# A two-layer graph attention kernel: the matrix units of layer 1 in one list, and node loads five deep

## The chip, the cores and the metric

The kernel runs on one core of a Trainium2 chip. The metric is device microseconds (us) of the whole launch, the median of a few runs. The engines have short names in the profile: PE is TensorE, ACT is ScalarE, DVE is VectorE, POOL is GpSimd, SP is SyncE, which here only issues DMAs. PEld is PE's weight load.

## What is computed

A graph of 50,000 nodes (64 features each) and 25,000 edges, sorted by destination. First comes an MLP block on normalised nodes and summed edge attributes; then a block of two graph attention layers. The change touches only the first attention layer, of which this is the core (`n_nodes` self-loops are appended to the edges first):

```python
def _gat_layer(x, src, dst, n_nodes, W, a_src, a_dst, b):
    h = x @ W
    alpha_s = h @ a_src
    alpha_d = h @ a_dst
    e = jax.nn.leaky_relu(alpha_s[src] + alpha_d[dst], NEG_SLOPE)
    m = jax.ops.segment_max(e, dst, num_segments=n_nodes)
    w = jnp.exp(e - m[dst])
    z = jax.ops.segment_sum(w, dst, num_segments=n_nodes)
    alpha = w / (z[dst] + 1e-16)
    out = jax.ops.segment_sum(alpha[:, None] * h[src], dst, num_segments=n_nodes)
    return out + b
...
h = _gat_layer(x, src, dst, n_nodes, W1, a_src1, a_dst1, b1)
h = jax.nn.relu(h)
out = _gat_layer(h, src, dst, n_nodes, W2, a_src2, a_dst2, b2)
```

## The kernel before

The two attention layers are one function, `layers`. Edges lie as 196 columns of 128 partitions, cut into five **parts** of 48, 48, 48, 32 and 20 columns (`PARTS`), here called part 0 to part 4. A node that no edge points to needs only the matrix work; a node with edges needs the softmax over them first, and its result stands in a column of its last edge.

In layer 1 (index 0 in the code) four engines work at once, each through its own program, held together by semaphores:

- POOL gathers the source row of every edge into tile `F`, one indirect DMA per column (L1258), 196 of them in order of the columns. When all of layer 1 is stored it gathers again for layer 2 (L1276).
- DVE does `part(0, k)` for k = 0 to 4. The dot products of the part's own rows `S` come first (L1461, L1463), then the wait for the part's gathered rows, the cast of L1481, the dot products on `F`, leaky ReLU, running maxima and differences (to L1506). Then it needs ACT: L1508 waits for the exponentials. After it come a wide multiplication (L1509), 65 scans (L1514), small operations, and three wide ones (L1528, L1530, L1532); the last one sets `merged`. Then the next part begins.
- PE, ACT and SP do the **matrix units**. A unit is 8 rows per partition: 49 node units, 25 edge units (6, 6, 6, 4, 3 by part) and at the end one `lead` unit. A unit goes through three steps on both PE and ACT: `turn` (PE transposes, ACT copies, L1383), `hidden` (PE matmul, ACT ReLU, L1390) and `linear` (PE matmul, ACT copies out, L1405). They are software-pipelined: step s does turn of unit s, hidden of unit s-1, linear of unit s-2. Edge units wait for `merged` of their part, node units for their load from DRAM (L1202).
- Between groups of units, ACT does `weights(0, k)`: the two exponentials of part k (L1420, L1422), which wait for DVE's differences.

What sets the order is a plan written out by hand: a first group of 9 node units; then, for each part k, the exponentials of part k, and behind them a group with part k's edge units and 10 node units. Part 4 has its 3 edge units alone. Each group is run to its end with the pipeline drained (`run`), on PE and on ACT, before the next thing begins. As ACT is in order, the exponentials of part k+1 come only after all units of part k's group.

SP goes through the units in the same order: for a node unit it issues the load of the unit three further on (`NB = 3` buffers), then waits until the unit's `linear` is out and stores it; at a part's first edge unit it first stores `merged_rows` (L1222), which the `lead` chain reads back. After part 4, `leads(0)` on DVE joins segments that cross partitions: it needs all `merged_rows` stored and gathered, an exponential from ACT's `joins` (L1426, after its last edge unit), then a `lead` unit goes through PE and ACT and is stored. With that stored, POOL starts layer 2.

Of the kernel before, what the change touches and what calls it, by code (L numbers as in the profile page):

```python
# [13 lines left out]
P = 128  # L14
# [6 lines left out]
D = 64  # L21
# [1079 lines left out]
def layers(nc, con, W):  # L1101
# [3 lines left out]
    with ExitStack() as ctx:  # L1105
        tmp = Mem(nc, ctx, "layers")
        NP = len(PARTS)
        NB = 3
        NO = 2
# [34 lines left out]
        node_in, lin_in, rest_in = ([sem(f"{n}{k}") for k in range(NB)] for n in ("node_in", "lin_in", "rest_in"))  # L1144
# [23 lines left out]
        assert sum(u[0] == "node" for g in plan for u in g) == CHUNKS  # L1168
        number = {u: i for i, u in enumerate(u for g in plan for u in g)}
# [22 lines left out]
        edge_units = sum(u[0] == "edge" for g in plan for u in g)  # L1192
# [4 lines left out]
        def _(sp):  # L1197
            def load(i):
                if i >= NB:
                    sp.wait_ge(turned, number[("node", i - NB)] + 1)  # L1200
                parts, view = node_view(W["tab1"], i, WIDE)
                sp.dma_start(dh[0:parts, i % NB], view[:, :, 0:D]).then_inc(node_in[i % NB], 16)  # L1202

            for i in range(NB):
                load(i)
# [3 lines left out]
            for group in plan:  # L1209
                for u in group:  # L1210
                    if u[0] == "node":
                        if u[1] + NB < CHUNKS:
                            load(u[1] + NB)
                        sp.wait_ge(lin_out, number[u] + 1)
                        parts, view = node_view(W["tab2"], u[1], ROW)
                        sp.dma_start(view, lin[0:parts, u[1] % NO]).then_inc(table_saved[u[1] % NO], 16)
                    elif u[0] == "edge":
                        k = part_of(u)
                        if u[1] == STARTS[k]:
                            cols = slice(STARTS[k], STARTS[k + 1])  # L1220
                            sp.wait_ge(merged, k + 1)
                            sp.dma_start(merged_view[:, cols, :], F[:, cols, :]).then_inc(merged_saved, 16)  # L1222
                        sp.wait_ge(lin_out, number[u] + 1)
                        cols = slice(u[1], u[1] + 2 * pairs_of(u))
                        sp.dma_start(edge_rows[:, cols, :], S[:, cols, 0:ROW]).then_inc(edge_saved, 16)
                    else:
                        sp.wait_ge(lin_out, number[u] + 1)
                        sp.dma_start(W["tab2"][N + E2:TAB2_ROWS, :], lead2[:]).then_inc(lead_saved, 16)
# [69 lines left out]
        def _(pe):  # L1298
            def turn(u):
                i = number[u]  # L1300
                n = pairs_of(u)
                if u[0] == "node":
                    pe.wait_ge(node_in[u[1] % NB], 16 * (u[1] // NB + 1))
# [6 lines left out]
                for a in range(n):  # L1310
# [4 lines left out]
                    else:  # L1315
                        rows = dh[:, u[1] % NB, 2 * a:2 * a + 2] if u[0] == "node" else pair[:]
# [22 lines left out]
            def run(units):  # L1339
                for s in range(len(units) + 2):  # L1340
                    if s < len(units):
                        turn(units[s])
# [20 lines left out]
            for k, group in enumerate(plan[:-2]):  # L1363
                run(group)
# [316 lines left out]
```

## Time and profile before

| | us |
|---|---|
| median of 3 runs | 2023.67 |
| the runs | 2025.39, 2023.67, 2013.06 |
| the profiled execution | 2012.0, its span 2010.2 |
| layer 1 in that span | about 938 to 1411 |
| layer 2 in that span | about 1411 to the end |

| engine | busy us in the span | share |
|---|---|---|
| PE | 762.0 | 38% |
| DVE | 1032.5 | 51% |
| ACT | 615.5 | 31% |
| POOL | 1224.5 | 61% |

Outside the span the profiled execution has 1.8 us. Busy shares over the whole span mix stages with different limits; for this change the stretch from 938 to 1411 is the one to look at, and in it what each engine waits for. A timeline row has the start and the duration in us, the instruction, and in brackets the time that its engine sat idle before it and what released it. A row "x2" or "x32" merges that many records.

### The profile page before, as it was taken

How to read it: one execution, taken by the hardware profiler on the slowest of the kernel's cores; microseconds unless marked ns; L12 is line 12 of the kernel's file. 1: busy time of each engine (PE TensorE's matmuls, PEld its weight loads, DVE VectorE, ACT ScalarE, POOL GpSimd, SP SyncE). 2: the span in 40 equal slices, each digit the busy share in tenths (PEclk: the TensorE clock that was granted, in tenths of full speed). 3: DMA queues.
4: the chain of work that ended last, by engine and by line, in shares of the span. 5: the costliest groups of instructions: out<-in, count | busy, mean ns of one | idle time of the engine just before them, and what ended most of it. 6: DMA issues, size and time to landing. Idle time of an engine off the chain costs nothing.

```text
span 2010.2 us, 22240 instructions
## 1 busy us (share of the span) xinstructions
PE 762.0 (38%) x5773; PEld 487.9 (24%) x5773; DVE 1032.5 (51%) x2519; ACT 615.5 (31%) x1780; POOL 1224.5 (61%) x1019
## 2 busy tenths in 40 slices
PE   0144555453788888871326354463000000000000
PEld 0133444342344444430215233342000000000000
DVE  0356676776567676651292837334364866740000
ACT  0145555553566666650214232242000000000000
POOL 1057888887177743314787878000787878477776
PEclk9966666666899999995668687787555555555555
DMA  3886777775599876635827374452807266400000
GB/s 98 330 270 137 153 164 146 163 161 102 171 277 268 277 236 210 219 113 169 269 76 139 90 144 82 106 102 58 245 17 214 51 183 168 152 31 18 17 18 15
DMA packets 302149, 294.57 MB, mean 147 GB/s; under 512 B 186586, under 2 KB 227876, under 8 KB 300412
## 3 DMA queue, kind: packets, MB, share of 16 engines
q1 hardware_dynamic: 207394, 151.78, 27.0%
q10 hardware_dynamic: 41242, 104.35, 14.7%
q0 software_dynamic: 53440, 37.62, 12.6%
q8 instruction: 26, 0.43, 0.1%
q14 instruction: 47, 0.39, 0.1%
HBM read 143.98 MB, written 151.82 MB: 147 GB/s over the span
## 4 chain that ended last, share of the span: by engine, by line
POOL 21%; DVE 9%; DMA 7%; PE 7%; issue 7%; ACT 1%; POOLq 0%; SPq 0%; DVEq 0%; ACTq 0%
POOL out_dram L1287 9%; POOL F_layers L1276 9%; DMA dh_layers<-node_table 4%; DVE F_layers L1514 4%; PE ps_h_layers L1325 3%; POOL F_layers L1258 2%; PE ps_t_layers L1335 2%; DMA out_dram<-oout_layers 2%; PE ps_n_layers L1313 2%; PE ps_n_layers L1317 1%; DVE F_layers L1528 1%; DVE F_layers L1532 1%; DVE F_layers L1509 1%; DVE S_layers L1530 1%; DMA dx_layers<-node_table 1%
## 5 line engine op out<-in xcount | busy, mean ns | idle before, releaser
L846 POOL DMA_INDIRECT agg_tables<-tot_agg,idx_agg x196 | 313.0, 1597 | 160.1 <-DVE idx_agg L663 84.1
L1041 POOL DMA_INDIRECT ring_mlp<-node_table,dtile_dense x196 | 198.3, 1012 | 232.9 <-issue 185.8
L1276 POOL DMA_INDIRECT F_layers<-node_table,idx_layers x196 | 247.9, 1265 | 74.5 <-issue 59.1
L1258 POOL DMA_INDIRECT F_layers<-node_table,src_all x196 | 253.9, 1296 | 59.8 <-issue 59.8
L1287 POOL DMA_INDIRECT out_dram<-S_layers,rowidx_all x196 | 198.2, 1011 | 81.5 <-issue 62.1
L1066 PE MATMUL ps_h_mlp<-hxT_mlp,w_dense 128*128 128x512 f32 x392 | 191.6, 612 | 4.2 <-ACT hid_mlp L935 4.2
L761 PE MATMUL ps_n_agg<-lo_agg,hi_agg 128*128 128x392 bf16 x196 | 67.3, 493 | 213.6 <-DVE lo_agg L706 213.6
L935 ACT ACTIVATE hid_mlp<-ps_h_mlp,hbias_dense 128x512 f32<-128x512 f32 x196 | 124.6, 681 | 33.9 <-PE ps_h_mlp L1066 28.6
L1383 ACT COPY gT_layers<-ps_n_layers 128x512 f32<-128x512 f32 (+1 forms) x75 | 43.5, 581 | 294.2 <-PE ps_n_layers L1313 151.4
L1352 PE MATMUL ps_m_layers<-ident_all,m_layers 128*128 128x128 f32 x4 | 1.2, 387 | 345.6 <-DVE m_layers L1497 345.6
L821 ACT ACTIVATE square_agg<-xs_agg,negmean_dense 128x64 f32<-128x64 f32 x392 | 130.6, 337 | 0.0
L777 PE MATMUL ps_t_agg<-part_agg,eq_agg 128*128 128x64 bf16 x2352 | 123.0, 233 | 0.0
L777 PEld LDWEIGHTS ps_t_agg<-part_agg,eq_agg 128*128 128x128 bf16 x2352 | 117.1, 125 | 0.0
L1096 PE MATMUL ps_y_mlp<-hid_mlp,w_dense 128*64 128x512 f32 x392 | 95.7, 606 | 47.7 <-ACT hid_mlp L935 47.7
L1420 ACT ACTIVATE sc_layers<-sc_layers 128x96 f32<-128x96 f32 (+2 forms) x10 | 2.7, 269 | 350.2 <-DVE sc_layers L1502 350.2
L1514 DVE TENSOR_TENSOR_SCAN F_layers<-sc_layers,last_layers,F_layers 128x48 f32<-128x48 f32 (+2 forms) x520 | 104.1, 279 | 0.3
L678 DVE TENSOR_SCALAR eq_agg<-krow_agg,srckey_early 128x512 bf16<-128x512 uint16 x196 | 95.9, 530 | 14.0 <-issue 9.2
L1562 DVE TENSOR_TENSOR sm_layers<-lead_layers 128x1 f32<-128x1 f32 x1 | 0.2, 159 | 196.2 <-DMA lead_layers<-merged_rows,leadat_all 196.2
L993 DVE TENSOR_TENSOR row_mlp<-ps_o_mlp,xt_mlp 128x512 f32<-128x512 f32 x49 | 34.0, 693 | 123.4 <-PE ps_o_mlp L1085 117.6
L1335 PEld LDWEIGHTS ps_t_layers<-bd_all,hT_layers 128*128 128x128 f32 x590 | 82.9, 201 | 38.1 <-issue 36.9
L1066 PEld LDWEIGHTS ps_h_mlp<-hxT_mlp,w_dense 128*128 128x128 f32 x392 | 67.1, 191 | 91.3 <-issue 51.9
L1313 PE MATMUL ps_n_layers<-ident_all,F_layers 128*64 128x128 f32 x392 | 33.6, 333 | 146.0 <-DVE F_layers L1532 146.0
(264 smaller groups left out, 1888.6 us busy)
## 6 DMA issues: line engine op xcount, KB each, us to landing
agg_tables<-zero_early ACTq DMA_DIRECT2D x48, 544.0 KB, 6.5
node_table<-zero_early SPq DMA_DIRECT2D x48, 528.0 KB
node_table<-row_mlp ACTq DMA_DIRECT2D x48, 528.0 KB
ag_mlp<-agg_tables ACTq DMA_DIRECT2D x48, 512.0 KB, 4.5
own_rows<-ring_mlp SPq DMA_DIRECT2D x49, 264.0 KB, 5.2
node_table<-lin_layers SPq DMA_DIRECT2D x48, 264.0 KB, 2.6
lin_layers<-node_table SPq DMA_DIRECT2D x48, 264.0 KB, 3.9
xs_agg<-in_x_dram SPq DMA_DIRECT2D x48, 256.0 KB, 3.0
```

Source lines behind the costliest of these rows:

```text
L678: nc.vector.tensor_scalar(eq[:, b, j], krow[:, b].rearrange("p (m i) -> p i m", i=GT), con["srckey"][:, bass.ds(g * GT + j, 1)], None, ALU ...
L777: mm = nc.tensor.matmul(ps_t[b][:, i, 0:D], eq[:, b, j, i], part[:, b, v, j], start=(j == 0 and v == 0), stop=(j == GT - 1 and v == 2))
L821: ins = nc.scalar.activation(square[:, b, j], xs[:, b, j], ACT.Square, bias=con["negmean"][:, bass.ds(g * J + j, 1)], accum_out=con["rstd" ...
L846: nc.gpsimd.indirect_dma_start(out=W["sums"], out_offset=bass.IndirectOffsetOnAxis(ap=idx[:, b, i:i + 1], axis=0), in_=tot[:, b, i], in_of ...
L935: nc.scalar.activation(hid[:, r % 2, m, n * 512:n * 512 + 512], ps_h[m][:], ACT.Relu, bias=con["hbias"][:, m:m + 1]).then_inc(hid_out, 1)
L1041: nc.gpsimd.indirect_dma_start(out=ring[:, slot, i, :], out_offset=None, in_=W["tab1"], in_offset=bass.IndirectOffsetOnAxis(ap=con["dtile" ...
L1066: nc.tensor.matmul(ps_h[m][:], con["w1"][:, m * P:m * P + P], hxT[:, r % 2, n * 512:n * 512 + 512], start=True, stop=True).then_inc(hid_do ...
L1258: nc.gpsimd.indirect_dma_start(out=F[:, c, :], out_offset=None, in_=halves, in_offset=bass.IndirectOffsetOnAxis(ap=con["src2"][:, c:c + 1] ...
L1276: nc.gpsimd.indirect_dma_start(out=F[:, c, :], out_offset=None, in_=W["tab2"], in_offset=bass.IndirectOffsetOnAxis(ap=idx2[:, c:c + 1], ax ...
L1287: nc.gpsimd.indirect_dma_start(out=W["out"], out_offset=bass.IndirectOffsetOnAxis(ap=con["rowidx"][:, c:c + 1], axis=0), in_=S[:, c, 0:D], ...
L1335: mm = nc.tensor.matmul(ps_t[i % 2][:, a, 0:2 * ROW], hT[:, i % 2, a * P:a * P + P], con["bd2"][:], start=True, stop=True)
L1514: ins = nc.vector.tensor_tensor_scan(F[:, cols, f], v[5], F[:, cols, f], last[:, f:f + 1] if k else 0.0, ALU.mult, ALU.add)
```

## The change

Three things change, all in layer 1.

1. All matrix units but `lead` stand in one list, `units`, and go through the three-step pipeline without being drained in between. `lead` follows alone.
2. The exponentials of part k are at fixed steps of that list: before steps 16, 26, 40, 54 and 67. The list is 16 node units; 10 node units; part 0's 6 edge units and 8 node units; part 1's and 8; part 2's and 7; and then part 3's 4 edge units and part 4's 3. So the exponentials of part k+1 stand on ACT ahead of the edge units of part k.
3. Node loads are five deep (`NH = 5`) instead of three. `dx`, a tile of layer 2, now shares the memory of `dh`.

The code of `turn`, `hidden` and `linear` is as it was but for the buffer numbers. The diff, cut:

```diff
         NB = 3
+        NH = 5
...
-        dh = tmp.sb("dh", [P, NB, J, D])
+        dh = tmp.sb("dh", [P, NH, J, D])
         lin = tmp.sb("lin", [P, NB, J, ROW])
-        dx = tmp.sb("dx", [P, NB, J, D])
+        dx = dh[:, 0:NB]
...
-        before = 9
-        plan = [[("node", i) for i in range(before)]]
-        for k in range(NP):
-            units = [("edge", c) for c in range(STARTS[k], STARTS[k + 1], UNIT)]
-            if k < NP - 1:
-                share = (CHUNKS - before) // (NP - 1)
-                units += [("node", before + k * share + i) for i in range(share)]
-            plan.append(units)
-        plan.append([("lead", 0)])
...
+        edges = [[("edge", c) for c in range(STARTS[k], STARTS[k + 1], UNIT)] for k in range(NP)]
+        shares_of = (16, 10, 8, 8, 7)
+        units, weights_at, taken = [], {}, 0
+        for k, share in enumerate(shares_of):
+            units += (edges[k - 2] if k >= 2 else []) + [("node", i) for i in range(taken, taken + share)]
+            taken += share
+            weights_at[len(units)] = k
+        assert taken == CHUNKS
+        units += edges[NP - 2]
+        tail_at = len(units)
+        units += edges[NP - 1]
...
-            for k, group in enumerate(plan[:-2]):
-                run(group)
             first = joins(0)
+            for s in range(len(units) + 2):
+                if s == tail_at:
+                    next(first)
+                if s < len(units):
+                    turn(units[s])
+                if 0 <= s - 1 < len(units):
+                    hidden(units[s - 1])
+                if 0 <= s - 2:
+                    linear(units[s - 2])
             next(first)
-            run(plan[-2])
-            next(first)
-            run(plan[-1])
+            for stage in (turn, hidden, linear):
+                stage(("lead", 0))
...
-            run(plan[0])
-            for k in range(NP):
-                weights(0, k)
-                run(plan[1 + k])
+            for s in range(len(units) + 2):
+                if s in weights_at:
+                    weights(0, weights_at[s])
+                if s < len(units):
+                    turn(units[s])
+                if 0 <= s - 1 < len(units):
+                    hidden(units[s - 1])
+                if 0 <= s - 2:
+                    linear(units[s - 2])
```

Where it moves things, first on ACT, around the exponentials of part 4 (`128x2x20`). Before, they stand behind the last node unit of part 3's group, and right behind them are part 4's edge units:

```order
L1390 ACTIVATE hT_layers<-ps_h_layers,gb1col_all 128x512
L1405 COPY lin_layers<-ps_t_layers 128x528 x2
L1420 ACTIVATE sc_layers<-sc_layers 128x2x20
L1422 ACTIVATE sc_layers<-sc_layers 128x2x20
L1383 COPY gT_layers<-ps_n_layers 128x512 x2
L1390 ACTIVATE hT_layers<-ps_h_layers,gb1col_all 128x512
L1383 COPY gT_layers<-ps_n_layers 128x256
```

In the changed kernel (whose lines are numbered otherwise: L1410 and L1412 are the exponentials) they stand in the middle of the list, with part 3's edge units behind them, the first of which comes out at `S_layers`:

```order
L1389 ACTIVATE hT_layers<-ps_h_layers,gb1col_all 128x512
L1404 COPY lin_layers<-ps_t_layers 128x528
L1410 ACTIVATE sc_layers<-sc_layers 128x2x20
L1412 ACTIVATE sc_layers<-sc_layers 128x2x20
L1382 COPY gT_layers<-ps_n_layers 128x512
L1389 ACTIVATE hT_layers<-ps_h_layers,gb1col_all 128x512
L1404 COPY lin_layers<-ps_t_layers 128x528
```

What moved past the exponentials is part 3's group of edge units; the copies are no longer doubled, as nothing is drained.

Then on SP, around the last store of `merged_rows` (`128x1320`, part 4). Before, node stores are what stands ahead of it, and part 4's edge stores follow:

```order
L1216 DMA node_table<-lin_layers 128x528 x3
L1216 DMA node_table<-lin_layers 106x528
L1222 DMA merged_rows<-F_layers 128x1320
L1225 DMA node_table<-S_layers 128x8x66 x2
L1225 DMA node_table<-S_layers 128x4x66
L1228 DMA node_table<-lead_layers 128x66
```

In the changed kernel part 3's four edge stores stand between its own `merged_rows` and part 4's:

```order
L1218 DMA node_table<-lin_layers 106x528
L1224 DMA merged_rows<-F_layers 128x2112
L1227 DMA node_table<-S_layers 128x8x66 x4
L1224 DMA merged_rows<-F_layers 128x1320
L1227 DMA node_table<-S_layers 128x8x66 x2
L1227 DMA node_table<-S_layers 128x4x66
```

Part 4's `merged_rows` moved behind the stores of part 3's last edge units, each of which waits for its unit's `linear` on ACT.

Last on PE, where part 4's edge units begin. Before, two of them are turned at once, after the join's first matmul (`ps_m_layers<-ident_all,m_layers`) and an empty pipeline:

```order
L1335 MATMUL ps_t_layers<-bd_all,hT_layers 128x132 x8
L1352 MATMUL ps_m_layers<-ident_all,m_layers 128x128
L1313 MATMUL ps_n_layers<-ident_all,F_layers 64x128 x16
L1325 MATMUL ps_h_layers<-gT_layers,gw1blk_all 128x512
```

In the changed kernel the first turn of part 4 stands ahead of `hidden` and `linear` of part 3's last units:

```order
L1337 MATMUL ps_t_layers<-bd_all,hT_layers 128x132 x4
L1345 MATMUL ps_m_layers<-ident_all,m_layers 128x128
L1315 MATMUL ps_n_layers<-ident_all,F_layers 64x128 x8
L1327 MATMUL ps_h_layers<-gT_layers,gw1blk_all 128x512
L1337 MATMUL ps_t_layers<-bd_all,hT_layers 128x132 x4
```

So two units of part 3 are still in the pipeline when PE stops to wait for part 4.

## Rows read from the trace of the kernel before

**Rows 1.** The page's first line.

```profile
span 2010.2 us, 22240 instructions
```

**Rows 2.** Waits of DVE, 936 to 1415 us: total us, times, longest.

```profile
DVE sc_layers L1508 <- ACT sc_layers L1420: 115.2, 4, 48.8
DVE idx_layers L1481 <- DMA F_layers<-node_table,src_all: 91.3, 3, 38.5
```

**Rows 3.** Timeline, DVE: start us, us, instruction, [idle before, releaser].

```profile
1105.82 0.21 DVE L1508 TENSOR_TENSOR sc_layers<-sc_layers,same_all 128x48 f32<-128x48 f32 x1 [6.09 <-ACT sc_layers L1420]
1198.40 0.21 DVE L1508 TENSOR_TENSOR sc_layers<-sc_layers,same_all 128x48 f32<-128x48 f32 x1 [18.38 <-ACT sc_layers L1420]
1288.69 0.19 DVE L1508 TENSOR_TENSOR sc_layers<-sc_layers,same_all 128x32 f32<-128x32 f32 x1 [41.85 <-ACT sc_layers L1420]
1373.17 0.18 DVE L1508 TENSOR_TENSOR sc_layers<-sc_layers,same_all 128x20 f32<-128x20 f32 x1 [48.83 <-ACT sc_layers L1420]
```

**Rows 4.** The timeline, DVE: landmarks of parts 2, 3 and 4.

```profile
1170.14 0.27 DVE L1481 CAST idx_layers<-F_layers 128x48 int32<-128x48 f32 x1 [19.07 <-DMA F_layers<-node_table,src_all]
1229.07 1.75 DVE L1461 TENSOR_TENSOR prod_layers<-S_layers,arow_all 128x1536 f32<-128x1536 f32 x1
1239.34 0.19 DVE L1481 CAST idx_layers<-F_layers 128x32 int32<-128x32 f32 x1
1312.67 1.48 DVE L1461 TENSOR_TENSOR prod_layers<-S_layers,arow_all 128x1280 f32<-128x1280 f32 x1
1318.97 0.18 DVE L1481 CAST idx_layers<-F_layers 128x20 int32<-128x20 f32 x1
1390.90 1.49 DVE L1532 TENSOR_TENSOR F_layers<-F_layers,S_layers 128x1280 f32<-128x1280 f32 x1
```

**Rows 5.** Timeline, ACT: first loads, edge units, node units.

```profile
980.97 0.59 ACT L1383 COPY gT_layers<-ps_n_layers 128x512 f32<-128x512 f32 x1 [30.71 <-PE ps_n_layers L1317]
1048.63 0.59 ACT L1383 COPY gT_layers<-ps_n_layers 128x512 f32<-128x512 f32 x1 [0.40 <-PE ps_n_layers L1313]
1051.61 0.59 ACT L1383 COPY gT_layers<-ps_n_layers 128x512 f32<-128x512 f32 x1 [0.43 <-PE ps_n_layers L1313]
1060.01 0.59 ACT L1383 COPY gT_layers<-ps_n_layers 128x512 f32<-128x512 f32 x1
1062.21 0.59 ACT L1383 COPY gT_layers<-ps_n_layers 128x512 f32<-128x512 f32 x1
```

**Rows 6.** Waits of PE, 936 to 1415 us, and one chain piece.

```profile
PE ps_n_layers L1317 <- DMA dh_layers<-node_table: 136.9, 22, 36.5
1158.56 8.92 DMA dh_layers<-node_table
```

**Rows 7.** Timeline, POOL: gathers beside DVE's scans and wide operations.

```profile
1113.20 1.02 POOL L1258 DMA_INDIRECT F_layers<-node_table,src_all  x1 [0.31 <-issue]
1163.92 0.94 POOL L1258 DMA_INDIRECT F_layers<-node_table,src_all  x1 [0.30 <-issue]
1208.20 9.21 POOL L1258 DMA_INDIRECT F_layers<-node_table,src_all  x1 [0.30 <-issue]
1217.71 0.96 POOL L1258 DMA_INDIRECT F_layers<-node_table,src_all  x1 [0.30 <-issue]
1223.49 3.09 POOL L1258 DMA_INDIRECT F_layers<-node_table,src_all  x1 [0.30 <-issue]
```

**Rows 8.** Timelines of SP, PE, DVE, POOL: part 4 merged to layer 2.

```profile
1392.42 0.35 SPq L1222 DMA_DIRECT2D merged_rows<-F_layers  x1
1392.44 3.55 PE L1313 MATMUL ps_n_layers<-ident_all,F_layers 128*64 128x128 f32 x32 [20.29 <-DVE F_layers L1532]
1398.72 0.16 DVE L1566 TENSOR_TENSOR sm_layers<-sm_layers,lead_layers 128x1 f32<-128x1 f32 x1 [5.16 <-DMA lead_layers<-merged_rows,leadat_all]
1402.62 0.29 DVE L1568 TENSOR_TENSOR val_layers<-val_layers,joins_all 128x128 f32<-128x128 f32 x1 [3.74 <-ACT val_layers L1426]
1411.71 0.95 POOL L1276 DMA_INDIRECT F_layers<-node_table,idx_layers  x1 [15.07 <-DMA node_table<-lead_layers]
```

More of the change, by code:

```diff
@@ L1191, in layers @@
         own_view = W["own_rows"].rearrange("(p c) f -> p c f", p=P)
-        edge_units = sum(u[0] == "edge" for g in plan for u in g)
+        edge_units = sum(len(e) for e in edges)
         share2 = CHUNKS // (NP - 1)
@@ L1198, in load @@
             def load(i):
-                if i >= NB:
-                    sp.wait_ge(turned, number[("node", i - NB)] + 1)
+                if i >= NH:
+                    sp.wait_ge(turned, number[("node", i - NH)] + 1)
                 parts, view = node_view(W["tab1"], i, WIDE)
-                sp.dma_start(dh[0:parts, i % NB], view[:, :, 0:D]).then_inc(node_in[i % NB], 16)
-            for i in range(NB):
+                sp.dma_start(dh[0:parts, i % NH], view[:, :, 0:D]).then_inc(node_in[i % NH], 16)
+            for i in range(NH):
                 load(i)
@@ L1208, in _ @@
                 sp.dma_start(S[:, cols, :], own_view[:, cols, :]).then_inc(own_in[k], 16)
[L1209 to L1228, printed above, removed]
@@ L1315, in turn @@
                     else:
-                        rows = dh[:, u[1] % NB, 2 * a:2 * a + 2] if u[0] == "node" else pair[:]
+                        rows = dh[:, u[1] % NH, 2 * a:2 * a + 2] if u[0] == "node" else pair[:]
                         mm = nc.tensor.transpose(ps_n[i % 2][:, a, :], rows.rearrange("p j c -> p (j c)"), con["ident"][:])
@@ L1337, in linear @@
                 mm.then_inc(lin_done, 1)
[L1339 to L1342, printed above, removed]
-                    if 0 <= s - 1 < len(units):
-                        hidden(units[s - 1])
-                    if 0 <= s - 2 < len(units):
-                        linear(units[s - 2])
             def joins(layer):
@@ L1406, in linear @@
                                ps_t[i % 2][:, 0:n, 0:2 * ROW].rearrange("p a (v c) -> p a v c", v=2)).then_inc(lin_out, 1)
-            def run(units):
-                for s in range(len(units) + 2):
-                    if s < len(units):
-                        turn(units[s])
-                    if 0 <= s - 1 < len(units):
-                        hidden(units[s - 1])
-                    if 0 <= s - 2 < len(units):
-                        linear(units[s - 2])
             def weights(layer, k):
@@ L1430, in joins @@
                 nc.scalar.activation(sm[:, 3:5 + layer], sm[:, 0:2 + layer], ACT.Exp).then_inc(join_act, 1)
-            run(plan[0])
-            for k in range(NP):
-                weights(0, k)
-                run(plan[1 + k])
+            for s in range(len(units) + 2):
[7 more added lines that the diff above has]
+                    linear(units[s - 2])
             joins(0)
-            run(plan[-1])
+            for stage in (turn, hidden, linear):
+                stage(("lead", 0))
             for k in range(NP):
```

27 lines of the change are left out of this document (23 added, 4 removed).

## The prediction

> **What bounds the kernel now.** I read the chain of work that ended last first: between 938 and 1411 us it goes through DVE's work on a part, then PE's edge units, then node loads, and back to DVE. It does not go through POOL's gathers except for the first part. The waits of DVE say why. In this stretch DVE waits 91.3 us for gathered rows, but also 115.2 us, in four waits, at L1508 for the exponentials of ACT [rows 2]. The timeline shows the four one by one: 6.09, 18.38, 41.85 and 48.83 us, for parts 1 to 4 [rows 3]. ACT isn't slow at an exponential; it has one group of units to finish first, and that group could start only after DVE merged the part before. So DVE, then matrix units, then DVE, in turn. For parts 3 and 4 the gathered rows had landed long before: their casts have no idle time ahead of them [rows 4].
>
> **The exponentials ahead of the edge units.** I rebuild DVE's time line with the waits for ACT gone. Times are those of this profile.
>
> Part 0 stays: its exponentials are due at about 1014.5, when the rows have come, and a delay would be taken up by DVE's wait for part 1's rows (one of the three that make 91.3 us [rows 2]).
>
> Part 1: rows have come as before; the wait of 6.09 goes, and DVE then waits that much longer for part 2's rows. Gain on the end so far 0.
>
> Part 2: cast at 1170.14 [rows 4], which was set by POOL (last gather of the part issued at 1163.92 [rows 7]) and stays. L1508 comes at 1198.40 - 18.38 = 1180.0, and all behind it 18.4 earlier: the next part's dot products start at 1229.07 - 18.4 = 1210.7 instead of 1229.07 and take 1239.34 - 1229.07 = 10.3 to the cast [rows 3, 4]. So DVE is ready for part 3's rows at 1221.0.
>
> Will they be there? This is the next thing that is late. Part 3's 32 gathers took from 1163.92 to 1217.71, 53.8 us [rows 7]; at one per 1.25 us (0.94 and 0.31 of issue) they need 40, so 13.8 were stalls, 8.3 of them in a single gather of 9.21 us beside the scans of part 2. DVE's wide operations, three of which now fall inside this stretch, cost a gather 3.09 each [rows 7], 2.15 more, so 6.4. Without such a long gather: 1163.9 + 40 + 5.5 + 6.4 = 1216; with it 1224. About 4 to 6 us of landing and waking on top (1163.92 to 1170.14 is 6.2, the gather itself in it). I take the cast at 1223, 2 us after DVE is ready.
>
> Part 3: from the cast to the wait is 1288.69 - 41.85 - 1239.34 = 7.5 us, and from L1508 to the next part's start 1312.67 - 1288.69 = 24.0 [rows 3, 4]. So the wait is reached at 1230.5, and DVE is through with part 3 at 1230.8 + 24.0 = 1254.8. Part 4: 6.3 to the cast (1318.97 - 1312.67), 5.4 to the wait (1373.17 - 48.83 - 1318.97): the exponentials are due at 1266.5.
>
> Is ACT there? After part 3's exponentials at 1230.8 it has 13 units to step through. Edge units went by at 1051.61 - 1048.63 = 2.98 us each, node units that had their data at 2.20 [rows 5]. I add 3 us for PE starting out of a wait: two turns took 3.55 us there [rows 8]. That makes 3 + 6 x 2.98 + 7 x 2.20 = 36.3, so 1267.1: a tie. I allow 2 us of delay. The stretches ahead of part 2 and part 3 have 77 and 51 us for 14 units (38.5), so nothing waits there.
>
> L1508 of part 4 then stands at 1269, not 1373.17. Part 4 is merged 19.2 later (1390.90 + 1.49 - 1373.17), at 1288.2 instead of 1392.4 [rows 3, 4]. **Gain 104.2 us.**
>
> **Five buffers.** A node load issued behind the edge stores took 8.92 us, and PE waits 136.9 us in 22 waits for loads, 36.5 and about 30 of them at the start, where the loads of `S` fill the queue and ACT sees no data until 980.97 [rows 5, 6]. With three buffers a load is asked for less than two steps before its unit, with five almost four, at 2.20 us a step 8.8 us. So the waits nearly go. Taken alone this shortens ACT's groups; with the exponentials moved it is what makes the tie at part 4 a tie. I give it no term of its own: its absence is a rival below. Two more loads ahead of `S` delay `S` by 2 us or so, hidden, as DVE waits for part 0's rows long after.
>
> **The undrained tail.** This is the cost. SP stores part 4's `merged_rows` at 1392.42, at once [rows 8]. Now two stores of part 3's units stand ahead, which need `linear` of units that are still in the pipeline; they move only after PE has turned part 4's first and second unit. Out of a wait PE takes 1.8 for one turn; with `hidden` and `linear` I put the first `linear` at 6 us after the merge, the second at 9, SP's `merged_rows` at 10. Before, the lead row landed 6.3 us after the store (1398.72 - 1392.42); behind a 264 KB store I take 7.7, so 17.7 instead of 6.3. But before, the chain waited for ACT until 1402.62 in any case, 10.2 after the merge [rows 8]. **Loss 17.7 - 10.2 = 7.5 us.** ACT's own end of units, about 3 us later with two units more, is hidden below that; it is also the lower bound of the loss. The upper is 14, if the stores queue behind each other.
>
> From L1568 to layer 2 nothing changes: 1411.71 - 1402.62 = 9.1. Layer 2 starts at 1288.2 + 17.7 + 9.1 = 1315 instead of 1411.7, and the rest has the same instructions. `dx` in `dh`'s memory costs nothing, since layer 1's turns are long done when layer 2 loads.
>
> **The sum.** 2012.0 - 104.2 + 7.5 = 1915.3 us for an execution like the profiled one (span 2010.2 [rows 1] and 1.8 around it). Two of the three runs before lie about 12 us above it, one at 1 us; for the median of a few runs I add half of that, 6, and say 1921.
>
> **A rule weighed.** On one row the gather of 9.21 us sat beside the scans of part 2, while beside the scans of part 1 gathers took 1.02 [rows 7]. If the scans did not hold a gather, the sum is as above. If every part's scans held one, part 3's rows come 8 us later, and part 4's up to 8 more. The Trainium skill (SBUF — State Buffer, "SBUF: two separate sides") says that a VectorE operation with two SBUF inputs can take the port pair it shares with GpSimd for the whole instruction, and the other fully blocks. The 3.09 us beside the wide operations agrees; the 1.02 us beside scans, which also have two inputs, does not agree with a block over all the scans. By the rule in its strict form the sum would be 1929 to 1937. So it is a rival, with a small chance.
>
> **The rivals.** (A) POOL's gathers are held in the scans of part 2 or 3, as once in the two scan stretches of rows 7: +8 to +16, so 1929 to 1937. The gathers then are the bound through part 3. Chance 0.17. (B) The node loads stay late, as DMA queues are denser in a shorter stretch: ACT's 13 units ahead of part 4's exponentials take 3 + 17.9 + 8.9 for the first load, + 7 x 3.3 (the pace of node units with waits, half again 2.20) = 53, so 1284 instead of 1269: 1936. For it: the row of 8.92. Against: only two loads remain to be issued in that stretch. Chance 0.17. (C) Slower: 16 node units now stand ahead of the first exponentials, and they can begin in earnest only at 980.97 [rows 5]. Each of the 11 that lack data then would have to take (1014.5 + 34 + 97 - 981) / 11 = 15 us to eat both DVE's 34 us of slack at part 1 (part of the 91.3) and the gain of 97. Below about 6 us each it costs nothing. If the loads were to crawl behind `S` at 18 us each, the time would be 2045. The chain's load of 8.92 speaks against it. Chance 0.02. (D) The waits for ACT merely turn into waits for gathered rows, because denser stores slow POOL's gathers, which end 85 us after part 2's last one. It would have to hold DVE until about 1373 at part 4, time within 1% of before, say 2010. Against it: the casts of parts 3 and 4 waited for nothing. Chance 0.03. The forecast has 0.61.
>
> **How the numbers follow.** The predicted time is 1921. The low end has no 2 us at the tie, 3 instead of 7.5 at the tail, and the profiled run's level instead of the median's: 1909, and 5 for what the landing and restart estimates may be off, 1904. The high end takes in B and A with its full 16 and the level of the slower runs: 1945. Less than 0.2 is outside. About 1% is what a measurement of this kernel can tell from no change. Faster by over 1%: forecast, A and B, 0.95; within 1%: D, 0.03; slower: C, 0.02.
>
> **What would show it.** Right: DVE's waits for ACT (L1508 before) fall from 115.2 to a few us; DVE waits a few us for part 3's rows; part 4 is merged near 1288; between that and the first gather of layer 2 there are about 27 us, not 19, with the wait for the lead row as the largest, and SP's last `merged_rows` about 10 us behind the merge; PE's waits for node loads after 981 nearly gone. Wrong: a wait of over 10 us at L1508 for part 4 (B), a gather of 8 to 10 us beside scans (A), the first exponentials after 1048 (C), or long idle time at the casts of parts 3 and 4 (D). If the tail stays at 19 us, the loss that I give to the undrained list isn't there.

## The result, and the profile after

| | us |
|---|---|
| before, median (2013.06 to 2025.39) | 2022.01 |
| changed, median of 4 runs (1933.05 to 1951.27) | 1940.48 |
| ratio of changed to before | 0.9626, interval 0.9588 to 0.9663 |
| forecast | 1921, 1904 to 1945 |
| the profiled execution of the changed kernel | 1951.27, span 1949.2 |

The change makes the kernel 3.7% faster; I had forecast 5.1% (1921 / 2023.67). By its ratio the time that answers to the 2023.67 of the prediction is 0.9626 x 2023.67 = 1948, 3 us above the range. The ratio on record is not the quotient of the two medians, which is 0.9597 and would put the time at 1942, inside the range; so by the number it is a near miss, and what counts is which steps of the working came out. The direction was right, and about a quarter of the gain is missing. The profiled execution is the slowest of the four, so its sum is wrong by more than the median's: 1951.3 against 1915.3, 36 us. That makes the missing time easy to find.

The waits of DVE in layer 1 of the changed kernel (us in total, times, longest) answer to [rows 2]. The exponentials' wait, which was 115.2 us in four, is 7.4 us in one; the wait for gathered rows has grown from 91.3 to 113.5; and the wait for the lead row, 5.16 before [rows 8], is 20.2.

```profile
DVE idx_layers L1477 <- DMA F_layers<-node_table,src_all: 113.5, 4, 36.4
DVE sm_layers L1562 <- DMA lead_layers<-merged_rows,leadat_all: 20.2, 1, 20.2
DVE sc_layers L1504 <- ACT sc_layers L1410: 7.4, 1, 7.4
```

DVE's timeline in the same execution gives the landmarks to set beside [rows 3, 4]. L1477 is the cast (L1481 before), L1504 the first instruction behind the exponentials (L1508 before), L1528 the one that merges a part (L1532 before).

```profile
1098.22 0.20 DVE L1504 TENSOR_TENSOR sc_layers<-sc_layers,same_all 128x48 f32<-128x48 f32 x1
1174.99 0.20 DVE L1477 CAST idx_layers<-F_layers 128x48 int32<-128x48 f32 x1 [31.60 <-DMA F_layers<-node_table,src_all]
1184.73 0.20 DVE L1504 TENSOR_TENSOR sc_layers<-sc_layers,same_all 128x48 f32<-128x48 f32 x1
1239.49 0.26 DVE L1477 CAST idx_layers<-F_layers 128x32 int32<-128x32 f32 x1 [13.88 <-DMA F_layers<-node_table,src_all]
1277.36 0.18 DVE L1477 CAST idx_layers<-F_layers 128x20 int32<-128x20 f32 x1
1290.15 0.18 DVE L1504 TENSOR_TENSOR sc_layers<-sc_layers,same_all 128x20 f32<-128x20 f32 x1 [7.41 <-ACT sc_layers L1410]
1307.90 1.50 DVE L1528 TENSOR_TENSOR F_layers<-F_layers,S_layers 128x1280 f32<-128x1280 f32 x1
1330.75 0.16 DVE L1562 TENSOR_TENSOR sm_layers<-sm_layers,lead_layers 128x1 f32<-128x1 f32 x1 [20.18 <-DMA lead_layers<-merged_rows,leadat_all]
```

Two things are to be seen. At parts 1 and 2 there is nothing in brackets at L1504: ACT was waiting for DVE. And the casts of parts 2 and 3 come late, at 1175.0 and 1239.5, where I had 1170.1 and 1223, with DVE idle ahead of them for rows that POOL had not gathered yet.

POOL's timeline says why. L1260 is the gather of source rows (L1258 before), L1278 that of layer 2.

```profile
1102.93 0.96 POOL L1260 DMA_INDIRECT F_layers<-node_table,src_all  x1 [0.31 <-issue]
1104.20 13.03 POOL L1260 DMA_INDIRECT F_layers<-node_table,src_all  x1 [0.30 <-issue]
1190.71 13.01 POOL L1260 DMA_INDIRECT F_layers<-node_table,src_all  x1 [0.31 <-issue]
1237.02 0.96 POOL L1260 DMA_INDIRECT F_layers<-node_table,src_all  x1 [0.30 <-issue]
1340.33 0.94 POOL L1278 DMA_INDIRECT F_layers<-node_table,idx_layers  x1 [15.47 <-DMA node_table<-lead_layers]
1498.15 12.96 POOL L1278 DMA_INDIRECT F_layers<-node_table,idx_layers  x1 [0.30 <-issue]
1589.94 8.98 POOL L1278 DMA_INDIRECT F_layers<-node_table,idx_layers  x1 [0.30 <-issue]
```

The scans of part 2 on DVE, in the same execution:

```profile
1188.61 14.29 DVE L1510 TENSOR_TENSOR_SCAN F_layers<-sc_layers,last_layers,F_layers 128x48 f32<-128x48 f32 x65
```

A gather beside the scans of part 1 took 13.03 us, and one beside those of part 2 13.01, where before part 1 had none and part 2 one of 9.21 [rows 7]. The second began 2.1 us into its scans and ended 0.8 us after the last of them (1203.72 and 1202.90). Layer 2 has two more, of 12.96 and 8.98 us, beside the scans of its parts 1 and 2, where the kernel before had none of over 4 us. The last gather of part 3 was issued at 1237.0; I had allowed 1216.

### The profile page after: what moved, and what is told of

The parts are those of the page before. It is cut to its first block, busy times and chain, and to the rows that moved or that the text cites. A ratio compares the mean times of both kernels' runs of the same rounds, so it can differ in the third digit from the quotient of the medians.

```text
span 1949.2 us, 22240 instructions
## 1 busy us (share of the span) xinstructions
PE 762.6 (39%) x5773; PEld 489.8 (25%) x5773; DVE 1031.5 (53%) x2519; ACT 611.2 (31%) x1780; POOL 1259.3 (65%) x1019
## 4 chain that ended last, share of the span: by engine, by line
POOL 32%; issue 9%; DMA 4%; DVE 4%; PE 2%; POOLq 0%; ACT 0%; SPq 0%; DVEq 0%; ACTq 0%
POOL F_layers L1260 12%; POOL F_layers L1278 10%; POOL out_dram L1289 10%; DMA out_dram<-oout_layers 2%; DMA dh_layers<-node_table 1%; DVE F_layers L1510 1%; PE ps_h_layers L1327 1%; PE ps_t_layers L1337 1%; PE ps_n_layers L1315 0%; DMA lead_layers<-merged_rows,leadat_all 0%; DMA merged_rows<-F_layers 0%; POOLq L1289 0%; DVE oout_layers L1542 0%; DVE F_layers L1524 0%; DVE F_layers L1528 0%
## 5 line engine op out<-in xcount | busy, mean ns | idle before, releaser
L1278 POOL DMA_INDIRECT F_layers<-node_table,idx_layers x196 | 266.9, 1362 | 74.9 <-issue 59.4
L1260 POOL DMA_INDIRECT F_layers<-node_table,src_all x196 | 267.8, 1367 | 59.7 <-issue 59.7
L1410 ACT ACTIVATE sc_layers<-sc_layers 128x96 f32<-128x96 f32 (+2 forms) x10 | 2.7, 268 | 480.0 <-DVE sc_layers L1498 480.0
L1327 PE MATMUL ps_h_layers<-gT_layers,gw1blk_all 128*128 128x512 f32 (+1 forms) x150 | 89.8, 684 | 119.9 <-ACT hT_layers L1389 119.5
L993 DVE TENSOR_TENSOR row_mlp<-ps_o_mlp,xt_mlp 128x512 f32<-128x512 f32 x49 | 33.9, 692 | 125.3 <-PE ps_o_mlp L1085 119.7
```

Of the source, the lines that this page charges most:

```text
L1260: nc.gpsimd.indirect_dma_start(out=F[:, c, :], out_offset=None, in_=halves, in_offset=bass.IndirectOffsetOnAxis(ap=con["src2"][:, c:c + 1] ...
L1278: nc.gpsimd.indirect_dma_start(out=F[:, c, :], out_offset=None, in_=W["tab2"], in_offset=bass.IndirectOffsetOnAxis(ap=idx2[:, c:c + 1], ax ...
L1327: nc.tensor.matmul(ps_h[:, 0:n * P], con["gw1blk"][:], gT[:, i % 2, 0:n * P], start=True, stop=True).then_inc(hid_done, 1)
```

## Where the missing 36 us are

| step | forecast | measured | later by |
|---|---|---|---|
| cast of part 2 | 1170.1 | 1175.0 | 4.9 |
| cast of part 3 | 1223 | 1239.5 | 16.5 |
| part 4 merged | 1288.2 | 1309.4 | 21.2 |
| first gather of layer 2 | 1315 | 1340.3 | 25.3 |
| layer 2 | 598.5 long | 608.9 long | 10.4 |

"Measured" is the start of a row, and for the merge 1307.90 + 1.50. 608.9 is 1949.2 - 1340.33. The first 16.5 is gathers, the next 4.7 mostly ACT's wait at part 4 (7.4 instead of the 2 allowed), the next 4.1 the tail, and the 10.4 in layer 2 goes with the two long gathers there. This execution is the worst of the four. The changed kernel profiled once more (`x12_change_again`, below), in an execution of 1937.25, has the same steps later by 11.6 at part 3's cast, another 3.1 at the merge, another 5.5 at the first gather of layer 2 and 1.8 in layer 2, 22 us in all: there too gathers are the largest item.

These are the theories for the experiments. **Held**: DVE's scans are issued one behind the other with no wait, and a gather of POOL can be caught beside them and then waits until they end; before, layer 1 didn't feel it, as ACT held DVE later anyway. Its rival: **traffic**, the denser stores and loads of a shorter layer 1 slow the gathers. **Order** against **depth**: which part of the change brings the gain. **Tail**: what the pipeline left undrained costs at part 4.

## Experiments: which part of the change brings the gain

`x1_depth_only` is the kernel before with five load buffers, the order untouched:

```diff
         NB = 3
+        NH = 5
...
-        dh = tmp.sb("dh", [P, NB, J, D])
+        dh = tmp.sb("dh", [P, NH, J, D])
...
```

> The kernel before with nothing but the node loads five deep (and dx in dh's memory). Theory 1 (order): the gain of the change is mostly the exponentials moved ahead; depth alone shortens each group of 10 node units by the load waits in it (one of about 8 us, four of about 2), some 16 us, of which parts 2, 3 and 4 each give back theirs: waits of DVE for ACT 18 -> 2, 42 -> 26, 49 -> 33, so 1975 to 1985, and DVE still waits over 50 us for ACT. Theory 2 (depth): depth is nearly the whole gain; 1940 to 1950.

Measured: 1975.89, ratio 0.9771 (0.9736 to 0.9807). DVE's waits for ACT:

```profile
DVE idx_layers L1483 <- DMA F_layers<-node_table,src_all: 104.2, 4, 35.3
DVE sc_layers L1510 <- ACT sc_layers L1422: 57.2, 3, 34.8
```

So depth alone brings 2.3%, by halving the waits for ACT (115.2 to 57.2, within a few us of what was expected), but cannot take them away.

`x2_list_three` is the changed kernel with three load buffers:

```diff
-        NH = 5
+        NH = 3
```

> The changed kernel with node loads three deep. Theory 1 (order): ACT had 58, 44 and 21 us to spare ahead of the exponentials of parts 1 to 3 and was late only at part 4; with three buffers it is some 10 to 15 us later there, so 1950 to 1955. Theory 2 (depth): 1990 or more. A third reading, that the list needs both, would show as a wait at part 3 as well and 1965 to 1975.

Measured: 1952.3, ratio 0.9678 (0.9642 to 0.9715).

```profile
DVE idx_layers L1477 <- DMA F_layers<-node_table,src_all: 82.8, 4, 38.3
DVE sc_layers L1504 <- ACT sc_layers L1410: 34.7, 2, 17.9
```

The order alone brings 3.2%. What five buffers bring on top of it is less sure: 0.5 points by the changed kernel's first ratio (0.9626, the intervals overlap), 0.9 by its second (0.9585, below). Theory "order" holds: the two parts work on the same waits, so their gains don't add. One thing I had not expected is where ACT was late: at part 4 (17.9), but also 16.8 at part 0, behind the 16 node units that now stand ahead of its exponentials. DVE had slack there, as the prediction says of part 0. And in this execution no gather beside the scans of parts 1 and 2 in layer 1 was held for over 4 us, and the cast of part 3 came as early as this:

```profile
1220.17 0.19 DVE L1477 CAST idx_layers<-F_layers 128x32 int32<-128x32 f32 x1 [3.84 <-DMA F_layers<-node_table,src_all]
```

## Experiments: what holds the gathers

`x4_scan_gaps` lets DVE wait for its own result after every fifth of the 65 scans. This works on the layer 2 scans as well:

```diff
                 for f in range(D + 1):
                     ins = nc.vector.tensor_tensor_scan(F[:, cols, f], v[5], F[:, cols, f],
                                                        last[:, f:f + 1] if k else 0.0, ALU.mult, ALU.add)
+                    if f % 5 == 4 and f < D:
+                        link(ins)
```

> The changed kernel, with DVE waiting for its own result after every fifth scan of L1510 (13 such waits in a part, both layers). Theory A (held): the scans issued back to back never let a gather of POOL in once it is held; a short gap every 1.1 us lets one through. The longest gather beside the scans falls from 13 us to under 3, the gathers of layer 1 end some 20 us earlier, and with layer 2 the kernel is 15 to 35 us faster: 1905 to 1925. Theory B (chance or DMA): the long gathers come from queue traffic and not from the scans; they stay, and the time is 0 to 10 us longer for the waits: 1940 to 1950.

Measured: 1904.19 (1902.89 to 1907.74), ratio 0.943 (0.9399 to 0.9461). A second series ran it beside the changed kernel (`x11_gaps_again`):

> The changed kernel with a gap after every fifth scan, again, on the chip of this call: 28 to 38 us below the changed kernel beside it, spread under 6 us, no gather over 5 us.

Measured: 1908.47, ratio 0.9483 (0.9459 to 0.9506), 24 us below the changed kernel beside it, a little less than expected. The groups by line, POOL, of the changed kernel first (gathers of layer 2 and of layer 1: x, busy us, mean ns, idle before):

```profile
L1278 POOL DMA_INDIRECT F_layers<-node_table,idx_layers x196 | 266.9, 1362 | 74.9 <-issue 59.4 <-DMA node_table<-lead_layers 15.5
L1260 POOL DMA_INDIRECT F_layers<-node_table,src_all x196 | 267.8, 1367 | 59.7 <-issue 59.7
```

and with gaps:

```profile
L1260 POOL DMA_INDIRECT F_layers<-node_table,src_all x196 | 233.9, 1193 | 59.7 <-issue 59.7
L1278 POOL DMA_INDIRECT F_layers<-node_table,idx_layers x196 | 233.5, 1191 | 75.6 <-issue 59.4 <-DMA node_table<-lead_layers 16.2
```

With gaps 33.9 and 33.4 us are gone from POOL's two series of gathers, and no gather lasts over 4 us. What that costs DVE is seen in one row, the scans of part 1, which took 14.31 us without gaps:

```profile
1095.62 15.93 DVE L1510 TENSOR_TENSOR_SCAN F_layers<-sc_layers,last_layers,F_layers 128x48 f32<-128x48 f32 x65
```

1.6 us of DVE a part buy back up to 13 us of POOL. From 1016 us to the cast of part 3 the DMA engines moved 124 GB/s with gaps and 110 without, so the traffic is denser while the gathers are faster, and "traffic" falls. The spread of the runs shrinks too, from 18 us to 5, as it would if the chance of a held gather were gone.

`x10_sparse_gaps` has four gaps in the 65 scans (`f % 16 == 15`).

> The changed kernel with only four gaps in the 65 scans, after every sixteenth. If a held gather gets through at the next gap and not before, the longest gathers beside scans with a carried column last about 16 x 0.22 = 3.5 us, and beside part 0's 16 x 0.16 = 2.6; the time lies between the kernel without gaps and that with thirteen, about 1915. If one gap is enough to free POOL for the rest of the stretch, the time equals that with thirteen gaps.

Measured: 1922.0, ratio 0.9551 (0.9527 to 0.9575), above the 1915 expected and between the kernels with 13 gaps and with none in the same series (0.9483 and 0.9585). POOL's timeline beside the scans of part 0, which DVE runs from 1018.54 to 1029.47:

```profile
1019.38 2.60 POOL L1260 DMA_INDIRECT F_layers<-node_table,src_all  x1 [0.30 <-issue]
1022.29 2.37 POOL L1260 DMA_INDIRECT F_layers<-node_table,src_all  x1 [0.30 <-issue]
1024.96 2.36 POOL L1260 DMA_INDIRECT F_layers<-node_table,src_all  x1 [0.30 <-issue]
1027.63 2.36 POOL L1260 DMA_INDIRECT F_layers<-node_table,src_all  x1 [0.30 <-issue]
1030.29 0.96 POOL L1260 DMA_INDIRECT F_layers<-node_table,src_all  x1 [0.30 <-issue]
```

These rows show the mechanism best. Where one gather lasted 10.37 us before, there are now four, each let through at a gap: they end 2.67 us apart, which is 16 scans at 10.35 / 65 = 0.16 us and the gap. A held gather gets through at the next gap, and the next one is held again. Beside the scans of parts 1 and 2 it doesn't show like this: no gather that began there took over 2.31 us, and the 3.5 expected was not seen.

Was this in the kernel before as well? `x8_before_gaps` puts the same 13 gaps into it.

> The kernel before with the same gaps after every fifth scan. This tells whether the change itself made the held gathers costly. Theory A (exposed): before, layer 1 was held by ACT in parts 3 and 4, so held gathers there were hidden; gaps bring only what layer 2 gains, 5 to 15 us: 2007 to 2017, and the wait for ACT stays near 115 us. Theory B (same in both): gaps bring as much as in the changed kernel, 36 us: 1985.

Measured: 2013.96 beside 2012.78, ratio 1.0001 (0.9984 to 1.0018): no gain at all, less than the 5 us that were the least I had expected of "exposed", and far from the 36 of its rival. Its waits of DVE:

```profile
DVE sc_layers L1508 <- ACT sc_layers L1420: 150.4, 4, 50.0
DVE idx_layers L1481 <- DMA F_layers<-node_table,src_all: 60.0, 2, 38.4
```

The gathers come earlier, the wait for them falls from 91.3 to 60.0, and the wait for ACT takes all of it and rises from 115.2 to 150.4. So the held gathers were in the kernel before, hidden behind ACT, and the change laid them bare. In layer 2 the gaps bring 6 us (598.5 to 592.7). Layer 1 is longer for them: layer 2 begins at 1425.6, not 1411.7. The longer scans, in a chain where DVE and ACT take turns, account for about 5 x 1.6 = 8 us of these 14. The profiled execution is also the slowest of the ten, 6 us above their median (2020.15 and 2013.96); whether that is the rest stays open.

How often is a gather caught? `x12_change_again` is the changed kernel once more.

> The changed kernel again, so that the three others of this call can be set beside it on one chip, and for one more profile of its gathers. If the first profile is typical, at least two of the four scan stretches with a carried column (parts 1 and 2 of both layers) hold a gather for over 8 us, and the span is 1930 to 1950. If it was the exception, none or one does.

Measured: 1932.67, ratio 0.9585 (0.9551 to 0.9618). Its gathers of over 5 us in layer 1:

```profile
1021.55 10.37 POOL L1260 DMA_INDIRECT F_layers<-node_table,src_all  x1 [0.30 <-issue]
1112.53 5.97 POOL L1260 DMA_INDIRECT F_layers<-node_table,src_all  x1 [0.30 <-issue]
1185.78 13.03 POOL L1260 DMA_INDIRECT F_layers<-node_table,src_all  x1 [0.30 <-issue]
```

In part 0 the scans start from the constant 0.0; from part 1 on each starts from a column carried over from the part before (`last_layers` in the rows). Only one of the four stretches with a carried column held a gather for over 8 us, and one more for 6, less than I had expected of it. Over the six profiled executions of kernels without gaps, the scans of part 0 (no carried column) held a gather for 10.3 to 10.4 us in 12 of 12 stretches, and those of parts 1 and 2 held one for over 5 us in 13 of 24: 1 of 4 before, 4 of 4 in the first profile of the changed kernel, 2 of 4 in its second. Of these 25 held gathers 24 end 0.81 to 0.83 us after the last scan, and one 0.44: whatever their start, they end with the scans. But beside the scans of part 3 in layer 1, which also carry a column and are 32 columns wide instead of 48, none was held: in the four profiles where gathers were still running there, all nine that began beside the scans took 1.02 us at most. So the first profile was an unlucky one. What decides whether a gather slips through in a stretch with a carried column stays open, and so does why none was held at part 3.

## Experiments: the tail, and ACT at part 4

SP's timeline of the changed kernel at the end of layer 1:

```profile
1296.27 0.35 SPq L1224 DMA_DIRECT2D merged_rows<-F_layers  x1
1298.95 19.09 SPq L1227 DMA_DIRECT2D node_table<-S_layers  x4
1318.08 0.58 SPq L1224 DMA_DIRECT2D merged_rows<-F_layers  x1
1320.22 3.12 SPq L1227 DMA_DIRECT2D node_table<-S_layers  x3
```

The four stores of part 3's edge units reach from 1298.95 to 1318.04, as the last two wait for units held in the pipeline. Part 4's `merged_rows` follows at 1318.08, 8.7 us after the merge at 1309.4. From the merge to the first gather of layer 2 it takes 30.9 us, against 19.3 before.

`x3_drain_last` drains the pipeline ahead of part 4's edge units, on PE and on ACT:

```diff
-            for s in range(len(units) + 2):
-                if s == tail_at:
-                    next(first)
...
+            run(units[:tail_at])
+            next(first)
+            run(units[tail_at:])
...
```

> The changed kernel, with the pipeline drained ahead of part 4's edge units on PE and ACT, so that part 3's stores and part 4's merged_rows are not held behind part 4's turns. If the undrained list costs what the trace shows in the tail (30.9 us from part 4 merged to the first gather of layer 2, against 19.3 before), the tail is back at about 20 and the kernel 10 us faster: 1930. If the tail is long for another reason (queue traffic), it stays near 31 and the time at 1940.

Measured: 1929.45, ratio 0.9534 (0.9494 to 0.9574). Part 4's `merged_rows` is now issued at the merge, but the lead row still comes late:

```profile
1292.99 9.02 SPq L1227 DMA_DIRECT2D node_table<-S_layers  x4
1302.83 2.75 SPq L1224 DMA_DIRECT2D merged_rows<-F_layers  x1
```

```profile
1318.72 0.16 DVE L1565 TENSOR_TENSOR sm_layers<-sm_layers,lead_layers 128x1 f32<-128x1 f32 x1 [14.75 <-DMA lead_layers<-merged_rows,leadat_all]
```

15.9 us from the store to the lead row, not 6.3: stores of part 3 end right ahead of it, and the issue of `merged_rows` itself takes 2.75 us where it took 0.35 [rows 8]. The tail is 25.7 us. So draining brings back 5 us here. The other 6 I put down to queue traffic; here that rests only on the stores ending so late. The kernel is some 1% faster, which is more than the 5 us of one profile; what of that is luck with held gathers can't be told (its profile has one in parts 1 and 2 of layer 1, not two).

With the luck taken out by gaps, three kernels ran side by side in one series: `x5_gaps_three_out`, `x6_gaps_all_drained` and `x7_gaps_drain_last`. The kernel before took 2012.78 in it, not the 2021.94 of the series before, so the times expected are best read as ratios to 2022: 1900 is 0.940. In the first, node units have three output buffers instead of two:

```diff
...
-                sp.dma_start(view, lin[0:parts, u[1] % NO]).then_inc(table_saved[u[1] % NO], 16)
+                sp.dma_start(view, lin[0:parts, u[1] % NL]).then_inc(table_saved[u[1] % NL], 16)
...
```

> The changed kernel with scan gaps and three output buffers for node units instead of two. If ACT is late at part 4 (6.5 us of wait in the run with gaps) because its copies wait for stores to land, that wait falls to about 2 and the time to about 1900. If the stores are slow because the queue is full, the third buffer fills too and the time stays within 2 us of 1904.

Its reason is seen in the changed kernel: ACT waits for its output buffers until their stores have landed, 46.9 us in six waits, 30.6 of them in the first one, behind the loads of `S`. Two more stand right ahead of part 4's exponentials.

```profile
ACT lin_layers L1404 <- DMA node_table<-lin_layers: 46.9, 6, 30.6
```

```profile
1279.56 0.60 ACT L1404 COPY lin_layers<-ps_t_layers 128x528 f32<-128x528 f32 x1 [3.37 <-DMA node_table<-lin_layers]
1285.94 0.60 ACT L1404 COPY lin_layers<-ps_t_layers 128x528 f32<-128x528 f32 x1 [3.62 <-DMA node_table<-lin_layers]
1289.88 0.24 ACT L1410 ACTIVATE sc_layers<-sc_layers 128x40 f32<-128x40 f32 x1
```

Those 7.0 us are about as much as DVE's wait of 7.41. Measured with three buffers: 1901.28, ratio 0.9447 (0.9431 to 0.9462), not separable from the kernels with gaps alone (0.943 and 0.9483). The waits for output buffers are gone from ACT's list, and its longest is now for the turns of node units:

```profile
ACT gT_layers L1384 <- PE ps_n_layers L1321: 87.7, 12, 33.1
```

In the changed kernel these were 38.4 us in eight. Between the exponentials of part 3 and of part 4 they are 6.1 us, in two waits, while PE waits 5.8 for the loads of those units. DVE's wait at part 4 is 4.2 us, not the 2 expected, and it was 6.5 and 4.3 in the two profiles with gaps alone. So late loads stood right behind the full output buffers; to take away the first of the two alone brought little.

> The changed kernel with scan gaps, exponentials at the same places of the list, but the pipeline drained at each of them and ahead of part 4's edge units. Theory 1 (the order is what counts): draining costs ACT 2 to 3 us a time, and ACT has time to spare but at part 4: 1900 to 1905, as the tail is shortened too. Theory 2 (the undrained pipeline counts): 1915 or more.

`x6_gaps_all_drained` cuts the list at every set of exponentials and at part 4: the pipeline is empty at each cut.

```diff
...
+            cuts = [0] + sorted(weights_at) + [tail_at]
+            for a, b in zip(cuts, cuts[1:]):
+                run(units[a:b])
+            next(first)
+            run(units[tail_at:])
...
```

Measured: 1893.66, ratio 0.9399 (0.9381 to 0.9417), at the low end of what was expected (1900 to 1905 is 0.940 to 0.942).

> The changed kernel with scan gaps and the pipeline drained only ahead of part 4's edge units. The tail from part 4 merged to the first gather of layer 2 falls from about 31 to 26 us, as in the run without gaps: 1899. If the tail is set by queue traffic alone, 1904.

`x7_gaps_drain_last` is `x3_drain_last` with gaps. Measured: 1891.09 (1890.44 to 1891.80), ratio 0.9394 (0.9378 to 0.941), as expected (1899 is 0.939), though the tail fell to 19.4 us, not to 26. Its rows at the end of layer 1:

```profile
1269.20 8.79 SPq L1227 DMA_DIRECT2D node_table<-S_layers  x4
1280.62 0.73 SPq L1224 DMA_DIRECT2D merged_rows<-F_layers  x1
1288.88 2.53 SPq L1227 DMA_DIRECT2D node_table<-S_layers  x3
```

```profile
1290.57 0.16 DVE L1567 TENSOR_TENSOR sm_layers<-sm_layers,lead_layers 128x1 f32<-128x1 f32 x1 [8.82 <-DMA lead_layers<-merged_rows,leadat_all]
1300.01 0.94 POOL L1278 DMA_INDIRECT F_layers<-node_table,idx_layers  x1 [11.55 <-DMA node_table<-lead_layers]
```

Here part 3's stores end 2.6 us before the merge (0.8 in `x3_drain_last`), the lead row comes 9.9 us behind the store, and the tail is 1300.01 - 1280.59 = 19.4 us: all that the undrained pipeline had cost, 13 us beside the 32.4 of `x4_scan_gaps`, is back. That `x6_gaps_all_drained` is within 3 us of it says that leaving the pipeline undrained between the parts is worth next to nothing; what counts is where the exponentials stand.

Last, both together, `x9_gaps_drain_three`:

> Scan gaps, a drain ahead of part 4's edge units, and three output buffers for node units. If the third buffer takes away the 5 us that DVE waits for ACT at part 4, it comes out 3 to 5 us under the version with two (ratio 0.9394 to before): ratio 0.937 to 0.938. If not, the ratio stays at 0.939 to 0.940.

Measured: 1893.21, ratio 0.9399 (0.9371 to 0.9428). DVE's wait at part 4 goes from 5.2 only to 3.9 us. The third buffer is not worth having. The best version is `x7_gaps_drain_last`, 6% under the kernel before and about 2% under the changed one.

## Why the prediction was right and wrong

- **What bounds the kernel.** Right: the exponentials' wait was the bound, and moving them took it away: 115.2 to 7.4 us.
- **The time line of DVE.** Its own steps came out: part 3 from its cast to part 4's cast took 37.9 us (1239.49 to 1277.36) where I had 37.8, and from L1504 of part 4 to the merge 19.25, where I had 19.2.
- **The step that failed** is the sentence "Without such a long gather: 1163.9 + 40 + 5.5 + 6.4 = 1216; with it 1224", from which I took a cast at 1223. I had the mechanism as rival A, at 0.17, after one long gather in two stretches of rows 7. In the profile there were two in those two, each of 13.0 us and not 9.2, and part 1's, which I had not counted, shifted part 2. It made part 3 late by 16.5 us. What it would have been without them shows in the profile of `x2_list_three`: there the cast of part 3 came at 1220.2, against my 1223. With one of 13.02 (`x3_drain_last`) the same cast came at 1232.2, with 5.97 and 13.03 (`x12_change_again`) at 1234.6, with two of 13.0 at 1239.5. Over all profiles such a stretch holds a gather about every other time, so the fair price for layer 1 was half of two times 10 us or so, not nothing. The row of part 0, caught in both layers, was in the trace before, and should have raised the chance. Rival A as priced, 1929 to 1937, also left out layer 2, as did the sum: "the rest has the same instructions" gave layer 2 its old 598.5 us, and it took 608.9 in the profiled execution, with two gathers held, and 600.2 in the second profile, with none but part 0's.
- **What the gaps say.** With gaps the kernel is at 1904.19 and 1908.47; by their ratios (0.943 and 0.9483) that answers to 1908 and 1919 beside the 1921 forecast. By the same measure that is 40 us under the changed kernel's first ratio (0.9626) and 21 under its second (0.9585), and 27 are missing, so the held gathers are enough to carry the missing time. But this doesn't test the rest of the sum: gaps also free the gathers beside part 0's scans, which were held before too and so were in the sum (layer 2 is 587.7 long in `x4_scan_gaps`, against 598.5 before). The other two terms, ACT at part 4 and the tail, were too cheap in the forecast, not too dear.
- **ACT at part 4.** I called it a tie and allowed 2 us. It was 7.4, in rival B's direction but half its size. What held ACT last in the changed kernel were copies that waited 7.0 us for output buffers, and I had looked only at input buffers; but with three output buffers ACT waited 6.1 us there for units whose loads were late, so B's cause was there as well, behind the other.
- **The tail.** Right in kind, short in size: 30.9 us instead of 19.3, so 11.6 lost, where I had 7.5, inside the bounds of 3 and 14. SP's store came 8.7 us after the merge (10 forecast), but from there the lead row took 12.7 us, not 7.7, behind four edge stores.
- **Part 0** (rival C) and **D** didn't come about. In `x2_list_three` ACT was 16.8 us late at part 0, and part 1's cast came no later for it (1085.2, and 1088.5 in the changed kernel).
- **The rule weighed.** The Trainium skill (SBUF — State Buffer, "SBUF: two separate sides"), that the loser of the port pair fully blocks for the whole instruction, was nearer to the truth than the one row I set against it. The page limits this, for an operation with two SBUF inputs, to GpSimd work that reads SBUF, which I had left out. And the rule is for one instruction, while a scan lasts 0.16 to 0.22 us. What the runs add is that a chain of them issued with no wait between them can hold one gather to its end: 13.03 us in a stretch of 14.3. Nor does the strict form, in which every part's scans hold one, come out: 11 of 24 stretches at parts 1 and 2 held none for over 5 us. That the port pair is the cause is not shown by any run; that the unbroken chain is, the gaps show. A row at 1.02 did not show that the scans never hold a gather.

## What to carry to other kernels

When a wait is removed, the next bound is often an engine whose stalls were hidden; price it from all its rows, the bad ones with their frequency, not from the better of two. Look for long runs of DVE instructions without a wait beside POOL's indirect DMAs: here they could shut one out for up to 13 us, and a wait about every microsecond cost DVE a tenth (14.31 to 15.93 us) and gave POOL its pace back. That pays only where POOL's gathers are on the critical path, as the kernel before shows, which gained nothing. Software pipelining across a point where the next unit isn't ready left finished work, and whatever was queued behind it, stuck in the pipeline: drain there.

## What was not expected of the hardware

A gather caught beside scans without a carried column was held in 12 of 12 stretches, for 10.3 to 10.4 us; beside scans with one in 13 of 24, for up to 13.03, and in none of four beside the scans of 32 columns. They were let go 0.8 us after the last scan. With a gap after every sixteenth scan of part 0 gathers went through one per gap, 2.67 us apart; with a gap after every fifth, beside the scans of part 1, in 0.94 to 1.08 us each. And the issue of a `merged_rows` store took 2.75 us on SP instead of 0.35 when edge stores were right ahead of it.
